# Filters' way down as eight unpadded tiles of 64 rows and 32 columns over two banks; leaky ReLU in ScalarE's copy; all images written out

**Trace summary.** One profiled execution on the slowest core, in us unless ns is written; L12 is line 12 of the kernel. 1 busy time (PEld: TensorE's weight loads), 2 busy tenths in 40 slices (PEclk: granted clock), 3 DMA queues, 4 the chain that ended last, 5 costly groups with the idle time before them and its releaser, 6 DMA issues.

```text
span 3863.4 us, 72651 instructions
## 1 busy us (share of the span) xinstructions
PE 3622.2 (94%) x22401; PEld 1790.8 (46%) x22401; DVE 2890.1 (75%) x5019; ACT 2972.7 (77%) x6992; POOL 41.3 (1%) x57
## 2 busy tenths in 40 slices
PE   6989999999999999999999999999999999999987
PEld 3444545354453544545354453544545354453423
DVE  4667778778777777778778787777778778787755
ACT  2888878878787887878878787887878878788852
POOL 0000000000000000000000000000000000000000
PEclk7889999999999999999999999999999999999998
DMA  2212120121211112120121211112120121211100
GB/s 76 58 39 61 40 70 7 51 59 39 72 35 37 45 42 67 40 70 7 50 59 40 72 30 42 45 42 67 40 70 7 51 59 40 72 30 41 34 17 11
DMA packets 75657, 177.20 MB, mean 46 GB/s; under 512 B 16352, under 2 KB 19040, under 8 KB 73184
## 3 DMA queue, kind: packets, MB, share of 16 engines
q1 hardware_dynamic: 74656, 170.38, 16.2%
q10 hardware_dynamic: 576, 1.57, 0.2%
HBM read 36.62 MB, written 17.30 MB: 14 GB/s over the span
## 4 chain that ended last, share of the span: by engine, by line
PE 80%; issue 7%; DVE 7%; ACT 6%; SPq 0%; ACTq 0%; DMA 0%; DVEq 0%; POOL 0%; POOLq 0%
PE ps L1102 29%; PE ps L1167 12%; PE ps L1130 12%; PE ps L1146 10%; PE ps L1718 3%; ACT ps L986 3%; PE ps L1768 2%; DVE mxh L680 2%; PE ps L1653 2%; PE ps L1750 2%; PE ps L1760 2%; PE ps L1665 2%; PE ps L1777 2%; DVE k L819 1%; ACT u L1048 1%
## 5 line engine op out<-in xcount | busy, mean ns | idle before, releaser
L986 ACT ACTIVATE ps<-ps,mxh 128x512 f32<-128x512 f32 x2048 | 1365.8, 674 | 196.3 <-DVE mxh L680 169.2
L680 DVE TENSOR_REDUCE mxh<-ps 128x1 f32<-128x512 f32 x2048 | 1309.9, 679 | 273.9 <-PE ps L1146 266.1
L977 ACT ACTIVATE prob<-ps 128x512 f32<-128x512 f32 x2048 | 1122.0, 611 | 354.2 <-PE ps L1130 347.3
L1130 PE MATMUL ps<-qs,ks 97*128 97x512 f32 x2048 | 892.6, 513 | 38.3 <-issue 29.1
L1146 PE MATMUL ps<-ks,qs 96*128 96x512 f32 x2048 | 703.1, 419 | 33.3 <-ACT ps L986 18.3
L1130 PEld LDWEIGHTS ps<-qs,ks 97*128 97x128 f32 x2048 | 353.9, 195 | 603.9 <-issue 356.2
L1167 PE MATMUL ps<-prob,vo 128*32 128x512 f32 x4096 | 580.2, 640 | 0.0
L1146 PEld LDWEIGHTS ps<-ks,qs 96*128 96x128 f32 x2048 | 404.1, 197 | 179.9 <-ACT ps L986 79.2
L986 ACT ACTIVATION_READ_ACCUMULATOR ps<-ps,mxh 128x1 f32 x2048 | 443.2, 216 | 0.0
L1102 PE MATMUL ps<-xn,wqk 128*128 128x512 f32 x512 | 246.1, 614 | 13.3 <-DVE lo L663 9.3
L1102 PE MATMUL ps<-wkv,xn 128*128 128x512 f32 x512 | 244.5, 607 | 3.7 <-DVE xn L607 3.7
(11 more groups left out here) (121 smaller groups left out, 3576.8 us busy)
## 6 DMA issues: line engine op xcount, KB each, us to landing
qs<-hi SPq DMA_DIRECT2D x256, 128.0 KB, 2.3
ks<-hi SPq DMA_DIRECT2D x248, 128.0 KB, 2.3
xb<-in_x SPq DMA_DIRECT2D x32, 512.0 KB, 4.3
qs<-lo SPq DMA_DIRECT2D x128, 128.0 KB, 2.3
xa<-xb SPq DMA_DIRECT2D x16, 1024.0 KB, 4.6
recs<-recd SPq DMA_DIRECT2D x64, 256.0 KB
out<-xn SPq DMA_DIRECT2D x32, 512.0 KB, 2.6
ks<-lo SPq DMA_DIRECT2D x124, 128.0 KB, 2.3
```

The costliest lines, as they stand in the source:

```text
L680: dve.tensor_reduce(mxh[:, k, e:e + 1], ps[:, MAX_BANKS[at % 3], :], AX_X, ALU.max, negate=True).then_inc(max_ok.sem, 1)
L977: act.activation(prob[:, n % 2, h, :], ps[:, k % 2, :], ACT.Exp).then_inc(p_ok.sem, 1)
L986: act.activation(ps[:, bank, :], ps[:, bank, :], ACT.Exp, bias=mxh[:, k, e:e + 1], accum_out=sumh[:, m // NT % 2, k, e:e + 1]).then_inc(su ...
L1130: pe.matmul(ps[:, k % 2, :], ks[0:STACK + 1, (u // 2) * Q4 + h, s * P:(s + 1) * P], qs[0:STACK + 1, u, h, :], start=True, stop=True).then_ ...
```

**Old kernel.**

- median of 3 runs: 3870.22 us (3865.36 to 3873.83)
- the profiled execution, device time: 3865.28 us
- its span: 3863.4 us
- mean granted TensorE clock: 0.957 of full speed
- busy: PE, DVE, ACT: 94%, 75%, 77%
- one image in the loop: about 232 us

**Task.**

```python
x = L0(x)   # 1x1 convolutions to Q, K, V (128 channels); attention over rows within each channel; 1x1 back; scale; + x
x = L1(x)   # group norm, 8-head attention over the 1024 pixels (32 channels a head), projection; + x
x = L2(x)   # group norm, linear attention (softmax over channels and over pixels), group norm, GELU, 1x1; + normed x
# L3: filtered leaky ReLU
out = x + bias[None, :, None, None]
out = sep_upfirdn(out, up_filter * 2, up=2, down=1, pad=(6, 5))     # columns, then rows: 32x32 -> 64x64
out = leaky_relu(out, 0.2) * sqrt(2)
out = sep_upfirdn(out, down_filter, up=1, down=2, pad=(5, 5))       # columns, then rows: 64x64 -> 32x32
```

**Change tried.**

1. **Way down without padding.** `dn_m` becomes 128x32: the 64x32 filter twice, one under the other. `short` makes eight matmuls a piece, each on 64 rows and 32 columns: four column tiles (PSUM partitions 0, 32, 64, 96) times two row tiles (SBUF partitions 0 and 64), the two row tiles writing to two neighbouring banks. There are now two hd pieces for each channel tile and one wd piece. VectorE transposes an hd piece as two instructions of 128x512, and a wd piece as one of 128x1024, with other strides. Since the channels and columns come out in another order, the way up uses two permuted forms of its filter, `up_w` for columns and `up_m` for rows.
2. **Leaky ReLU.** ScalarE's Copy of hu becomes Prelu with alpha 0.2; VectorE's `leaky` and the semaphore `u2_ok` are gone.
3. **Images written out.** `Fori`, `copied`, `number` and the register arithmetic of `Signal` are gone; Python's loop writes out all 16 periods.
4. **Order.** hd00 at half-step 51, hd01 at 53, wd0 at 54, hd10 and hd11 at 62, wd1 at 63; nothing of L3 at 52 and 59. `bank_free` and `TAIL` follow.

```diff
-    45: ["wu00"], 46: ["wu01"], 47: ["hu00", "rows3"], 48: ["leaky00", "hu01"], 49: ["hu02", "leaky01", "zt1"],
-    50: ["hu03", "leaky02"], 51: ["leaky03", "hd00a", "hd00b"], 52: ["hd01a"], 53: ["hd01b"], 54: ["wd0a", "wd0b"],
-    55: ["wu10"], 56: ["wu11"], 57: ["hu10"], 58: ["leaky10", "hu11"], 59: ["leaky11", "hd10a"], 60: ["hu12"],
-    61: ["turn4", "hu13", "leaky12", "rows4"], 62: ["leaky13", "hd10b", "hd11a", "hd11b"], 63: ["wd1a", "wd1b"],
+    45: ["wu00"], 46: ["wu01"], 47: ["hu00", "rows3"], 48: ["hu01"], 49: ["hu02", "zt1"], 50: ["hu03"], 51: ["hd00"],
+    53: ["hd01"], 54: ["wd0"], 55: ["wu10"], 56: ["wu11"], 57: ["hu10"], 58: ["hu11"], 60: ["hu12"],
+    61: ["turn4", "hu13", "rows4"], 62: ["hd10", "hd11"], 63: ["wd1"],
...
-        def periods(eng, first, period, last):
+        def periods(first, period, last):
...
             period(0, None, 1)
-            with eng.Fori(1, B - 1) as b:
-                period((b, 0), (b, -1), (b, 1))
-            period(B - 1, B - 2, None)
+            for b in range(1, B):
+                period(b, b - 1, b + 1 if b < B - 1 else None)
             last(B - 1)
...
-            def leaky(i, ct, q):
-
-                dve.wait_ge(u2_in.sem, u2_in(i, 4 * ct + q + 1))
-                tile = u2[:, q // 2, q % 2, :, :].rearrange("p a n -> p (a n)")
-                dve.scalar_tensor_tensor(out=tile, in0=tile, scalar=SLOPE, in1=tile,
-                                         op0=ALU.mult, op1=ALU.max).then_inc(u2_ok.sem, 1)
...
+                dve.wait_ge(hd_mm.sem, hd_mm(i, 2 * ct + p + 1))
+                for g in range(2):
+                    dve.transpose(d1[:, p, g * HALF:(g + 1) * HALF].rearrange("p (h c) -> p c h", h=H),
+                                  ps[:, bank_of(f"hd{ct}{p}", i) + g, :].rearrange("p (c w) -> p c w", w=W))\
+                        .then_inc(d1_ok.sem, 1)
...
                 dve.transpose(o3[:, ct, :].rearrange("p (h w) -> p h w", w=W),
-                              both(bank_of(f"wd{ct}", i)).rearrange("p (h c) -> p h c", h=H)).then_inc(o3_ok.sem, 1)
+                              both(bank_of(f"wd{ct}", i)).rearrange("p (a h c) -> p h a c", a=2, h=H)).then_inc(o3_ok.sem, 1)
...
-                    act.activation(u2[:, q // 2, q % 2, :, :].rearrange("p a n -> p (a n)"), both(bank_of(name, i)), ACT.Copy)                        .then_inc(u2_in.sem, 1)
+                    act.activation(u2[:, q // 2, q % 2, :, :].rearrange("p a n -> p (a n)"), both(bank_of(name, i)), ACT.Prelu,
+                                   alpha=SLOPE).then_inc(u2_in.sem, 1)
...
+                elif name == "hd11":
                     if b is None:
                         pe.wait_ge(u2_in.sem, u2_in(i, 7))
                     else:
+                        pe.wait_ge(d1_ok.sem, d1_ok(i, 5))
+                        pe.wait_ge(d1_ok.sem, d1_ok(i, 6))
...
-            def short(i, ct, half, p):
-
-                pe.wait_ge(u2_ok.sem, u2_ok(i, 4 * ct + 2 * half + p + 1))
-                for g in range(2):
-                    ins = pe.matmul(ps[64 * g:64 * g + 64, bank_of(f"hd{ct}{half}{'ab'[p]}", i), :], dn_m[:, :],
-                                    u2[:, half, p, g, :], start=True, stop=True)
+            def short(i, ct, p):
+
+                pe.wait_ge(u2_in.sem, u2_in(i, 4 * ct + 2 * p + 2))
+                for j in range(4):
+                    for g in range(2):
+                        rows = slice(64 * g, 64 * g + 64)
+                        ins = pe.matmul(ps[32 * j:32 * j + 32, bank_of(f"hd{ct}{p}", i) + g, :], dn_m[rows, :],
+                                        u2[rows, p, j // 2, j % 2, :], start=True, stop=True)
                 ins.then_inc(hd_mm.sem, 1)
...
+            def narrow(i, ct):
+
+                pe.wait_ge(d1_ok.sem, d1_ok(i, 4 * ct + 4))
+                for cb in range(4):
+                    for half in range(2):
+                        rows = slice(64 * half, 64 * half + 64)
+                        ins = pe.matmul(ps[32 * cb:32 * cb + 32, bank_of(f"wd{ct}", i) + half, :], dn_m[rows, :],
+                                        d1[rows, cb // 2, (cb % 2) * HALF:(cb % 2 + 1) * HALF], start=True, stop=True)
+                ins.then_inc(wd_mm.sem, 1)
```

More of the change, by code:

```diff
@@ L127, in __call__ @@
     def __call__(self, image, k):
[L128 to L134, removed]
+        return (image * self.per_image + k) * self.size + START
 def chain_kernel(nc, x, weights, vectors, rows, filters, consts, recd, out):
@@ L344, in chain_kernel @@
                  (wv1, weights["wv1"]), (wp1, weights["wp1"]), (wkv2, weights["wkv2"]), (wo2, weights["wo2"]),
-                 (avg16, consts["avg16"]), (up_m, filters["up_m"]), (dn_m, filters["dn_m"])]
-        PREP_V = 5
+                 (avg16, consts["avg16"]), (up_w, filters["up_w"]), (up_m, filters["up_m"]), (dn_m, filters["dn_m"])]
+        PREP_V = 6
         PREP_P = 5
         MAX_BANKS = (2, 3, 5)
-        def periods(eng, first, period, last):
+        def periods(first, period, last):
             first()
             period(0, None, 1)
-            with eng.Fori(1, B - 1) as b:
-                period((b, 0), (b, -1), (b, 1))
-            period(B - 1, B - 2, None)
+            for b in range(1, B):
+                period(b, b - 1, b + 1 if b < B - 1 else None)
             last(B - 1)
[L359 to L367, removed]
         def turn_at(n):
@@ L471, in last @@
                     side(name, None, i, None)
-            periods(sp, first, period, last)
+            periods(first, period, last)
             sp.wait_ge(stored.sem, stored(B, 0))
@@ L512, in last @@
                     side(name, None, i, None)
-            periods(pool, first, period, last)
+            periods(first, period, last)
         @block.vector
@@ L958, in last @@
                     side(name, None, i, None)
-            periods(dve, first, period, last)
+            periods(first, period, last)
         @block.scalar
@@ L1090, in last @@
                     side(name, None, i, None)
-            periods(act, first, period, last)
+            periods(first, period, last)
         @block.tensor
@@ L1535, in bank_free @@
                         pe.wait_ge(u2_in.sem, u2_in(i, 3))
-                elif name == "hd00a":
+                elif name == "hd00":
                     if b is None:
@@ L1608, in bank_free @@
                         pe.wait_ge(u2_in.sem, u2_in(i, 7))
-                elif name == "hd10b":
+                elif name == "hd10":
                     if b is None:
+                        pe.wait_ge(d1_ok.sem, d1_ok(i, 3))
                         pe.wait_ge(d1_ok.sem, d1_ok(i, 4))
@@ L1613, in bank_free @@
                         pe.wait_ge(u2_in.sem, u2_in(i, 8))
-                elif name == "hd11a":
+                elif name == "hd11":
                     if b is None:
@@ L1749, in wide @@
                     rows = slice(64 * p, 64 * p + 64)
-                    ins = pe.matmul(ps[:, bank_of(f"wu{ct}{half}", i) + p, :], up_m[rows, :], t1[rows, ct, half * HALF:(half + 1) * HALF],
+                    ins = pe.matmul(ps[:, bank_of(f"wu{ct}{half}", i) + p, :], up_w[rows, :], t1[rows, ct, half * HALF:(half + 1) * HALF],
                                     start=True, stop=True)
@@ L1754, in tall @@
             def tall(i, ct, q):
[L1756 to L1760 removed]
+                p, half = q // 2, q % 2
+                if p == 0:
+                    pe.wait_ge(u1_ok.sem, u1_ok(i, 2 * ct + half + 1))
@@ L1761, in tall @@
+                for a in range(2):
+                    rows = slice(64 * a, 64 * a + 64)
+                    ins = pe.matmul(ps[:, bank_of(f"hu{ct}{q}", i) + a, :], up_m[rows, :], u1[rows, half, p * HALF:(p + 1) * HALF],
                                     start=True, stop=True)
                 ins.then_inc(hu_mm.sem, 1)
-            def short(i, ct, half, p):
-                pe.wait_ge(u2_ok.sem, u2_ok(i, 4 * ct + 2 * half + p + 1))
-                for g in range(2):
-                    ins = pe.matmul(ps[64 * g:64 * g + 64, bank_of(f"hd{ct}{half}{'ab'[p]}", i), :], dn_m[:, :],
-                                    u2[:, half, p, g, :], start=True, stop=True)
-                ins.then_inc(hd_mm.sem, 1)
@@ L1772, in narrow @@
-            def narrow(i, ct, hh):
-                if hh == 0:
-                    pe.wait_ge(d1_ok.sem, d1_ok(i, 4 * ct + 4))
-                for p in range(2):
-                    ins = pe.matmul(ps[64 * p:64 * p + 64, bank_of(f"wd{ct}", i) + hh, :], dn_m[:, :],
-                                    d1[:, p, hh * HALF:(hh + 1) * HALF], start=True, stop=True)
-                if hh == 1:
-                    ins.then_inc(wd_mm.sem, 1)
+            def short(i, ct, p):
[5 more added lines that the diff above has]
+                                        u2[rows, p, j // 2, j % 2, :], start=True, stop=True)
+                ins.then_inc(hd_mm.sem, 1)
@@ L1830, in side @@
                 elif name.startswith("hd"):
[L1831 removed]
```

(4 more changed lines are left out.)

90 lines of the change are left out of this document (23 added, 67 removed), and 19 rows, old and new, of tables (BANK, TAIL, TAIL_BANK).

**Estimate beforehand.** TensorE was busy 94% of the span, but ScalarE saturated where the filters go up. Edges 26, tiles 15 and leaky ReLU 4 us make 45 off 3865.3: 3820, given as 3825 for the median; range 3780 to 3870.

**Effect.** The kernel now needs 1.8% less time.

The changed kernel takes 3801.5 us, median of 4 runs (3796.0 to 3810.3), against 3871.3 us before (4 runs, 3865.4 to 3873.8): a ratio of 0.9824, 95% interval 0.9802 to 0.9846. That is 70 us off, where 45 were forecast; the time lies inside the range. The profiled execution has a span of 3793.9 us, 69.5 less than before.

What follows compares the result with a forecast made beforehand.

Steps and rivals of the forecast that it cites:

- The path through the half-steps: Half-steps 51 to 63: 1.9 us gained at 51 to 55, 0.4 at 57 to 61, 1.3 lost at 61 to 63.
- rival 1: Way down: eight tiles run as two rounds of four, a stage costs 1.87 us, total 3887 us; 9%.
- half-way case: Way down: an eight-tile stage costs 1.35 us, between one round and two, total 3847 us; 7%.
- rival 3: VectorE's transposes with the new strides get cheap, total 3797 us; 12%.
- rival 2: ScalarE's copy: the slope's function needs its own table, two loads a copy, 308 us, total 4133 us; 3%.
- the rule on table sets: Skill page: ScalarE functions come in sets, a switch costs a load, and parametric ReLU isn't in the list of every set.
- The edges: Image boundaries: writing images out removes 13 back edges of 2.02 us TensorE idle time each, 26 us.
- Rival 6: Image boundaries: written out doesn't help, the gap returns as waiting for code, total 3851 us; 5%.
- Rival 4: First 8 us after a back edge: the low clock goes, 17 us more gained, total 3808 us; 15%.
- The tiles: Way down, half-steps 51 to 63: unpadded tiles and order save 1.0 us an image in 15 periods, 15 us.
- the one on the clock: Image ends and starts: low clock's sum stays, as hd11's and wd1's waits (3.1 us) replace the edge's idle time.
- rivals 4 and 5: The fifth: more low clock, one stretch an image gives 3850 us (8%), two give 3875 (4%).

Runs made afterwards that it cites:

- the second profile: The changed kernel run once more as it is, on the chip of e1, e3 and e4: 3806.0 us, span 3803.9.
- e7: e1 (images written out, padded tiles) with leaky ReLU as Prelu in ScalarE's copy and none on VectorE: 3780.3 us, ratio 0.9767.
- e1: The kernel before with the images written out and nothing else; padded tiles, their order and VectorE's leaky ReLU stay: 3782.9 us, ratio 0.979.
- e8: The kernel before with the loop kept and its back edge announced by a hint: 3825.2 us, ratio 0.9888.
- e3: The changed kernel with Copy on ScalarE and leaky ReLU back on VectorE; unpadded tiles and written-out images stay: 3797.5 us, ratio 0.9824.
- e5: The kernel before with two images a loop trip, 6 back edges in place of 13: 3835.3 us, ratio 0.991.
- e4: The changed kernel with hd10 moved from half-step 62 to 59, where TensorE waits for ScalarE: 3729.9 us, ratio 0.9644.
- e6: e1 plus a wait for VectorE's transposes of wd1 before an image's first logits, from the third image on: 3815.4 us, ratio 0.9859.

**Why the prediction was right, and which step failed.**

**The path through the half-steps held.** hd00 to wu10 was forecast at 10.7 us and is 10.80 (711.67 to 722.47), with the 0.5 us ahead of half-step 53's second maximum (0.44) and the 0.3 ahead of wu10 (0.28). Half-steps 57 to 60 gained 0.53, forecast 0.4. hd11 waits 2.10, forecast 2.1; wd1 0.51 and not 1.0, since the logits ahead of it ran at the low clock and covered the rest: in the one image of the 14 in which hd11's wait brought no low clock, wd1 waits 1.05 (at 2344.37 us).

**The stage** was taken at 1.10 us, from bounds of 1.00 and 1.87; it is 1.02, so rival 1 falls, and its half-way case. The Trainium skill, "TensorE: Matmul & The Clock Gate", "Part 3: Packing small matmuls — row/col tiling", put it near 1.02 by an estimate: the trace agrees. Its 7 us don't show in the path, since hd00 to wu10 came out 0.1 us longer than forecast and not shorter.

**The transposes** stayed at their price (1033 ns; the result's 1250, as before), so rival 3 falls. **Prelu** cost what Copy costs, without a load, so rival 2 falls, and the rule on table sets that was set against it changed nothing; 4 us in the tail were forecast, and 3.9 were measured there in the first profile. That this fits so well is luck: in the second profile the tail lost more clock, and was 1.6 us longer than before. With Prelu alone (e7 against e1) the stretch behind the last half-step 63 became 3.4 us shorter.

**The edges.** 26 us were forecast; the written-out images alone brought 82 (e1). The 26 are there, and e8 shows them with their cause. Rival 6 falls with them. Rival 4, the low clock behind the edges going away, gave 17 us more at 15%: where the edges' idle time alone goes it is right (e8, 16 us). In the changed kernel it is not: half-steps 0 to 10 still lose clock in 10 of 14 images, 0.96 us in the mean against 1.22, now behind hd11's wait. So its 3808, nearer to the result than the forecast's 3825, is near by luck. What no case had was the low clock ahead of the edge, at half-steps 60 to 63, which goes too when the loop goes, and 6.5 us of waits.

**The tiles.** 15 us of gain were forecast; with their order they cost 15 (e3 against e1). At the full clock the step was right. From e1 to e3, half-steps 51 to 60 gain 2.12 us (27.56 to 25.44), forecast 2.3, and 60 to the end would lose 1.2 where no low clock lies (an estimate: 16.7 us in e3's image 4 without its 1.7 of lost clock, all of which lies ahead of hd11's wait, against 15.5), forecast 1.3. But in the mean 60 to the end loses 3.13 (15.49 to 18.62) and half-steps 0 to 10 another 0.84: the new waits put the low clock back.

**The step that failed is the one on the clock**: "The edge's idle time goes, but hd11's and wd1's waits (3.1 us) come in the same place, so I let the sum of both stay." Read as a sum it came true, 6.34 us lost an image before and 6.60 after. But it counted the clock as one sum that stays, where it is two large terms: written-out images take 3.9 us an image away, and the new order brings 3.4 back (e3) or 4.2 (after). Each is larger than the step beside which it stands (2.02 for the edge, 1.0 for the tiles), so both parts came out wrong: the edges were undersized by 56 us, and the tiles, which cost 15, were taken for a gain of 15. These two errors have opposite signs; that the time lies in the range all the same, 25 us from the forecast, is luck. The forecast named the place and the reason and priced the clock only in rivals 4 and 5, as if it were a chance and not a consequence of the waits that it had itself worked out.

**What stays open.** Half-steps 20 to 28 gave 20 of the 25 us by which the result passed the forecast. With the images written out and nothing else (e1) the stretch gives 1.07 of the 1.41 us an image. 0.86 of them are lost clock (3.05 to 2.19 us, in e1 as in the changed kernel), and 0.2 is idle time: in the looped kernels TensorE waits ahead of half-step 28's logits for nothing that the profile shows, 2.8 us in all before and 6.0 us in e8, and in the written-out kernels it doesn't. The waits' view of e8:

```profile
PE ps L1131 <- issue: 6.0, 14, 0.6
```

Why the clock of this stretch differs no experiment isolates; it takes 28.2 to 29.7 us in the written-out kernels and 29.9 to 30.4 in the looped ones. Nor is it shown why the low clock between half-steps 60 and 63 goes with the loop. What the traces do show is a correlation with the two waits of half-step 61 that precede it, turn4's and hu13's together. In the looped kernels they are 1.5 us (0.87 and 0.64), and the clock is low in 11 of 14 images before, 10 in e8 and 7 in e5; in e4 1.38 us, and 2 images; in e1 1.06 and in e7 1.05 us, and none. No run lengthens these waits alone.

**What to carry to other kernels.**

Price a new wait on TensorE twice: once as its length, and once, where the trace shows the clock falling behind such waits, as what the work behind it takes at half the clock, for which the stretch behind a wait that is already in the trace gives the row. A cheaper tile is worth what its place lets it be: the same stages cost 15 us in an order that empties half-step 59 and queues hd10 and hd11 on one pair of banks, and gain 53 with hd10 moved to where TensorE waited anyway. When a change has several parts, run each part alone even if the sum fits: here it fitted where the path was forecast (2.91 us an image against 2.9 from half-step 51 on), with two parts wrong by 56 and 30.

**What the runs showed of the hardware.**

- A back edge cost TensorE 2.02 us of idle time, in which two or three packets of an instruction queue moved, and nothing when the branch was announced at the top of the trip (e8); with the clock behind it that was 43 us of the kernel.
- TensorE's granted clock falls to 1.2 of 2.4 GHz for a stretch behind some idle times: behind 2.02 us at an edge in 10 of 13, behind 2.10 us ahead of hd11 in 13 of 14, behind 1.25 us at half-step 60 in 10 of 14, behind 1.34 us at the image's start (e6) in 0 of 14. So the length of a wait alone doesn't tell; the runs don't show what does. The clock that the new order's waits lost was up to 4.2 us an image.
- Eight tiles of 64 rows and 32 columns over two banks, 16 instructions, take 1.02 us, as long as four tiles (1.00) and two (1.01).
- Prelu with an immediate slope takes 1055 to 1058 ns on 128x1024, Copy 1044 to 1061, and it needs no table load beside Exp and GELU.
